# A graph network kernel on one core: the order of work at the borders between its layers, and the place of the gathers in its last layer

## The chip, the cores and the metric

The kernel runs on one core of one Trainium2 chip. The metric is the device time of one execution in microseconds (us). Before the change it was 3712.14 us, the median of 3 runs (3709.14 to 3714.44).

## The reference

There are N = 100000 nodes with 64 features and E = 25000 edges (sorted by target) with 32 features. Cut to what matters:

```python
h = relu(layernorm(x))
x = x + L0(h)                    # one message pass, two dense layers
h = relu(layernorm(x))           # the input of the five layers
for l in range(5):
    n = leaky(h @ W1[l] + b1[l]) @ W2[l] + b2[l]
    e = leaky(edge_attr @ We1[l] + be1[l]) @ We2[l] + be2[l]
    agg = segment_sum(n[src] * e * dot_scale[l], dst)
    h = layernorm(h + agg * res_w[l]) * ln_g[l] + ln_b[l]
x = x + h
```

A node that is no target of an edge gets no sum, so its way through the five layers needs only its own row.

## The kernel before

**Stages.** `setup_edges`, `first_sums` and `first_mlp` prepare edges, compute the edge terms `e` of all layers into `e_d`, and make the x of the first message pass in `x1_d`. This takes the first 1200 us. Then `layers` runs the five layers; the change is in it alone.

**Tiles.** The edges are cut into 25 bodies (`BODIES`) of 1024 edges, 8 per partition (`ET = 8`). In a layer every body is worked on once. Its state tile `ST[:, w]` (one of 4 buffers) has 16 rows of 64 features for a partition: 8 of the edges' sources and 8 of their targets. The states of the targets (the dense half) are loaded whole from `st_d` by `load_state`, a DMA of 512 KB on SP's queue; then `look` on POOL overwrites the source half by 8 indirect DMAs (gathers, 128 rows each). TensorE transposes both halves (`turn_src`, `turn_dst`), computes the hidden layer and the message (`up`, `down`), VectorE multiplies by the edge terms (`msg`), sums along the sorted edges (`scan`) and adds the sums (`add_sums`), TensorE turns the result back (`back_src`, `back_dst`), VectorE takes statistics (`stats_src`, `stats_dst`, `norm`, `norm_shifts`), and ScalarE writes the new states into `NS` (`apply_src`, `apply_dst`), which SP stores to `st_d` (`store_state`). A layer's gathers read what any body of the layer before stored. This is the edge path.

**The node path.** Layers 0 to 3 also carry a piece of work of the nodes without edges with each body: 1000 nodes, loaded by `load_nodes` into `XN`, taken through all five layers in a closed form: statistics and centring (`n_stats`, `n_moments`, `n_centre`), a transpose (`n_in`), products with prepared matrices (`n_pair`, `n_cross`), five dependent rounds of a VectorE step `n_v(q)` and a ScalarE step `n_s(q)`, then `n_coef` (TensorE, L1700), `n_coef_set` (ScalarE, L1831), `n_final` (TensorE, L1704 and L1706), `n_out` and `n_add` (VectorE, L1991 and L1996), and `store_nodes` to the output. The last layer has no node path; instead `gain_last` and `sum_last` add the result to the targets' x (loaded into `XD`, 2 buffers, by `load_targets`), and `scatter` on POOL writes these rows to the output by 8 indirect DMAs; `scattered_all` waits until they have landed and then lets SP load the next `XD`.

**Order.** Each engine has its own list of steps with the number of bodies that each is ahead: `(1, down)` in step c works on body c+1. `staged` writes a layer: for c from -top to 24 it calls the steps of the list in order, for all bodies that exist; most steps lie in a loop of 4, the last few are written out. `all_layers` puts layer 0, a loop over layers 1 to 3, and layer 4 one after another, with `begin(l)` between. An engine works strictly in this order, and so does SP with its waits and DMA issues. `begin` on VectorE waits for the states and copies the layer's weights into `wcur` (L2005); `begin` on POOL waits for that copy before its first gather indices, and before the last layer also for all node stores (`on_out`), since `scatter` writes over rows of the same output.

At a layer's start POOL's gathers wait for the dense half of their body, which SP asks for in the new layer, after all state stores of the old one have landed. In the last layer POOL's list is:

```python
[(4, idx), (1, last_idx), (0, scatter), (3, look), (0, scattered_all)]
```

At the start of `layers`, SP first gives every counting semaphore a credit (L1494, 86 increments), waits for VectorE's memsets, and stores dummy data 4 times to `xd_d`, twice to `st_d` and twice to the output, with a wait behind each (L1498, L1501, L1503), so that the semaphores of these stores begin at 16. POOL's first gather waits for the first of these stores.

## Time and profile before

| | |
|---|---|
| median of 3 runs | 3712.14 us |
| the profiled execution | 3720.06 us |
| its span, first to last instruction | 3718.3 us |
| mean granted TensorE clock | 0.822 |
| busy: TensorE, VectorE, ScalarE, POOL | 66%, 66%, 54%, 55% |
| the chain that ended last, by engine | DVE 21%, PE 15%, ACT 13%, issue 10%, POOL 4%, DMA 3% |

The profiled execution took 1.76 us more than its span, which is start and end, and 7.9 us more than the median. Differences between traces are therefore read against 3720.06 and carried over to the median. Times in rows are us from the span's start. An entry in square brackets at a row's end is the time that the engine was idle before it and what released it; "issue" means nothing that the profile shows.

### The profile page before, as it was taken

The page shows a single profiled execution, that of the slowest core. Times are in us where ns is not written, and L with a number is a line of the kernel's source. Part 1 is how long each engine was busy: PE and PEld are TensorE (multiplying, and loading weights), DVE is VectorE, ACT ScalarE, POOL GpSimd, SP SyncE. Part 2 cuts the span into 40 slices and gives each one's busy share as a digit, 9 for nine tenths or more (in the row PEclk, how much of TensorE's full clock was granted, in tenths as well). Part 3 has the DMA queues.
Part 4 walks back from the last instruction along what each step waited for, and adds up shares of the span by engine and source line. Part 5 has one row for each costly group of instructions (what it writes and reads, how often), then busy time and mean ns, then how long its engine had stood idle before and what let it go on. Part 6 is the DMA issues. An engine that isn't in the chain of part 4 may idle for free.

```text
span 3718.3 us, 56392 instructions
## 1 busy us (share of the span) xinstructions
PE 2457.9 (66%) x11786; PEld 1312.0 (35%) x11786; DVE 2471.9 (66%) x9881; ACT 2004.3 (54%) x5224; POOL 2062.5 (55%) x2017
## 2 busy tenths in 40 slices
PE   3776777666998366667587775787757775444433
PEld 2433344332443133333244442444434443111111
DVE  3656666665777378878599995989869996322322
ACT  0222222224666388888477884877758785222222
POOL 3477777750000777776255543555355552777776
PEclk9988888878999578888799997999879997555555
DMA  7644454436775233333333332333233332111210
GB/s 285 194 122 116 120 138 120 118 82 200 253 255 197 82 115 117 128 120 113 105 103 121 115 101 89 111 113 121 84 99 121 121 112 98 60 57 59 64 54 22
DMA packets 285728, 446.50 MB, mean 120 GB/s; under 512 B 111955, under 2 KB 122551, under 8 KB 283444
## 3 DMA queue, kind: packets, MB, share of 16 engines
q1 hardware_dynamic: 191480, 374.78, 30.4%
q0 software_dynamic: 80000, 36.56, 6.4%
q10 hardware_dynamic: 14096, 33.75, 2.4%
q14 instruction: 133, 1.09, 0.1%
q8 instruction: 19, 0.31, 0.0%
HBM read 267.98 MB, written 202.86 MB: 127 GB/s over the span
## 4 chain that ended last, share of the span: by engine, by line
DVE 21%; PE 15%; ACT 13%; issue 10%; POOL 4%; DMA 3%; DVEq 0%; POOLq 0%; ACTq 0%; SPq 0%
DVE ly_WT L1964 6%; ACT ly_NS L1787 4%; ACT ly_NS L1779 3%; PE banks L1631 3%; DVE ly_t_st L1918 3%; POOL ly_X L1562 2%; POOL ly_ST L1575 2%; DVE ly_tn_st L1946 2%; PE banks L1706 2%; DMA ly_ST<-st_d,ly_gi 2%; PE bank L1661 2%; DVE ly_WT L1982 2%; ACT ly_ST L1766 1%; PE banks L1638 1%; PE banks L1612 1%
## 5 line engine op out<-in xcount | busy, mean ns | idle before, releaser
L1575 POOL DMA_INDIRECT ly_ST<-st_d,ly_gi x800 | 864.5, 1081 | 586.4 <-issue 306.4
L1562 POOL DMA_INDIRECT ly_X<-x_d,ly_gi x400 | 413.6, 1034 | 127.7 <-issue 127.4
L858 POOL DMA_INDIRECT agg_d<-fs_sums,fs_addi x200 | 330.8, 1654 | 148.6 <-issue 70.1
L1964 DVE TENSOR_REDUCE ly_WT<-ly_SQ 125x10 f32<-125x640 f32 x400 | 325.0, 812 | 119.7 <-ACT ly_SQ L1808 118.6
L1631 PE MATMUL banks<-ly_XT,wcur 64*128 64x512 f32 x500 | 184.0, 821 | 223.1 <-ACT ly_XDT L1744 223.1
L1684 PE MATMUL banks<-rhs,ly_TT 64*125 64x320 f32 x1600 | 329.9, 516 | 0.0
L1612 PE MATMUL banks<-ident,ly_ST 128*128 128x128 f32 x500 | 104.1, 346 | 296.7 <-DMA ly_ST<-st_d,ly_gi 272.5
L1918 DVE BATCH_NORM_STATS2 ly_t_st<-bank 128x6 f32<-128x64 f32 x1000 | 143.1, 215 | 223.2 <-PE bank L1661 223.1
L1808 ACT ACTIVATE ly_SQ<-banks 125x640 f32<-125x640 f32 x400 | 276.8, 693 | 22.9 <-PE banks L1684 19.8
L864 POOL DMA_INDIRECT flags<-in_x_dram,fs_gi x200 | 214.4, 1072 | 69.2 <-issue 50.2
L1779 ACT ACTIVATE ly_NS<-bank,ly_t_nb,ly_t_rs 128x64 f32<-128x64 f32 x800 | 248.7, 443 | 0.0
L1787 ACT ACTIVATE ly_NS<-bank,ly_t_nb,ly_t_rs 128x64 f32<-128x64 f32 x800 | 245.9, 406 | 0.0
L1586 POOL DMA_INDIRECT out_dram<-ly_XD,ly_li x200 | 198.3, 991 | 72.4 <-issue 65.0
L1887 DVE SCALAR_TENSOR_TENSOR ly_MSG<-banks,wcur,ly_E 128x512 f32<-128x512 f32 x125 | 93.8, 750 | 182.6 <-PE banks L1640 182.5
L1555 POOL COPY ly_gi<-srci 128x8 int32 (+1 forms) x25 | 6.0, 241 | 361.0 <-SPq L1494 360.9
L1183 PE MATMUL bank<-eat,wall 64*128 64x512 f32 x150 | 106.9, 799 | 147.1 <-ACT fs_E L911 147.1
L1638 PE MATMUL banks<-ly_XT,wcur 128*128 128x512 f32 x250 | 173.7, 783 | 41.0 <-ACT ly_HB L1749 33.8
L1684 PEld LDWEIGHTS banks<-rhs,ly_TT 64*125 64x125 f32 x1600 | 157.3, 211 | 123.0 <-issue 104.5
L1739 ACT ACTIVATE ly_XT<-banks,wcur 128x512 f32<-128x512 f32 x25 | 19.5, 778 | 330.3 <-PE banks L1612 307.5
L1612 PEld LDWEIGHTS banks<-ident,ly_ST 128*128 128x128 f32 x500 | 78.4, 181 | 337.3 <-DMA ly_ST<-st_d,ly_gi 310.9
L1749 ACT ACTIVATE ly_HB<-banks,wcur 128x1024 f32<-128x1024 f32 x125 | 139.3, 1114 | 86.8 <-PE banks L1631 86.8
L1704 PE MATMUL banks<-wrow,ly_SST 48*125 48x512 f32 x200 | 122.8, 696 | 83.4 <-ACT ly_SST L1831 83.4
(348 smaller groups left out, 6487.0 us busy)
## 6 DMA issues: line engine op xcount, KB each, us to landing
ly_ST<-st_d SPq DMA_DIRECT2D x100, 512.0 KB, 5.7
st_d<-ly_NS SPq DMA_DIRECT2D x77, 512.0 KB, 6.2
e_d<-fs_E SPq DMA_DIRECT2D x125, 256.0 KB
ly_E<-e_d SPq DMA_DIRECT2D x125, 256.0 KB, 8.1
st_d<-ly_NS SPq DMA_DIRECT2D x25, 1024.0 KB, 7.3
out_dram<-ly_ON SPq DMA_DIRECT2D x102, 250.0 KB
agg_d<-flags ACTq DMA_DIRECT2D x16, 1566.5 KB, 30.3
ly_XN<-x_d SPq DMA_DIRECT2D x100, 250.0 KB
```

The source lines that it names most:

```text
L858: pool.indirect_dma_start(out=agg_d, out_offset=bass.IndirectOffsetOnAxis(ap=addi[:, b.u, k:k + 1], axis=0), in_=sums[:, b.u, k, :], in_of ...
L864: pool.indirect_dma_start(out=G[:, b.w, k, :], out_offset=None, in_=x, in_offset=bass.IndirectOffsetOnAxis(ap=gi[:, b.w, k:k + 1], axis=0) ...
L1562: pool.indirect_dma_start(out=X1[:, b.w, k, :], out_offset=None, in_=x1_d, in_offset=bass.IndirectOffsetOnAxis(ap=gi[:, b.w, k:k + 1], axi ...
L1575: pool.indirect_dma_start(out=ST[:, b.w, k, :], out_offset=None, in_=st_rows, in_offset=bass.IndirectOffsetOnAxis(ap=gi[:, b.w, k:k + 1], ...
L1612: last = nc.tensor.transpose(IN[:, k * P:(k + 1) * P], ST[:, b.w, 2 * k:2 * k + 2, :].rearrange("p a f -> p (a f)"), ident[:])
L1631: last = nc.tensor.matmul(PS2[:, a * GRP:(a + 1) * GRP], wcur[a * F:(a + 1) * F, W1_C:W1_C + HID], XT[a * F:(a + 1) * F, b.u, :], start=Tr ...
L1684: last = nc.tensor.matmul(NODES[q % 2][0:CP, a * GRP:a * GRP + LEAD], TT[a * F:(a + 1) * F, b.w, q * CP:(q + 1) * CP], rhs[a * F:(a + 1) * ...
L1779: last = nc.scalar.activation(NS[:, b.u, ET + g, :], BACK_DST[:, g * F:(g + 1) * F], ACT.Identity, bias=t1["nb"][:, g:g + 1], scale=t1["rs ...
L1787: last = nc.scalar.activation(NS[:, b.u, g, :], BACK_SRC[:, g * F:(g + 1) * F], ACT.Identity, bias=t1["nb"][:, ET + g:ET + g + 1], scale=t ...
L1808: nc.scalar.activation(SQ[:, q % 2], NODES[q % 2][0:CP, :].rearrange("p (a c) -> p a c", a=2)[:, :, 0:LEAD], ACT.Square).then_inc(sn[f"sq{ ...
L1918: last = nc.vector.bn_stats(t1["st"][:, g, :], BACK_DST[:, g * F:(g + 1) * F])
L1964: nc.vector.tensor_reduce(WT[:, b.u, 2 * q:2 * q + 2, :, 0], SQ[:, q % 2].rearrange("p a (l f) -> p a l f", f=F), AX.X, ALU.add).then_inc( ...
```

## The change

Its four parts:

1. **Start.** The 8 dummy stores go; SP raises the 8 semaphores by 16 with plain increments, behind the 86 credits and before the wait for the memsets.
2. **Dense states and gathers at a border.** `load_ahead` on SP, in step 23 of a layer and ahead of `store_state` of body 23, waits for the last transpose of the layer and for the stores of the first four bodies, and loads the dense halves of bodies 0 to 3 of the next layer; `load_state` skips these four. The first `look` of a layer waits instead itself for all state stores. POOL's `begin` no longer waits for the new weights. The wait for the node stores before the last layer moves to `last_idx` of body 0.
3. **Closing order.** Steps 23 and 24 of layers 0 to 3 are replaced by lists `closing` on TensorE, ScalarE and VectorE, in which the edge path of body 24 comes before the node path of bodies 23 and 24. SP has no such list: its steps 23 and 24 keep `store_state`, `store_nodes`.
4. **Last layer.** POOL's list has `(3, look)` before `(0, scatter)`.

```diff
@@ staged
-    for c in range(count - turn * turns):
-        beside(c, turns, 0, count - turn * turns)
+    left = count - turn * turns
+    for c in range(left - 2 if tail else left):
+        beside(c, turns, 0, left)
+    if tail:
+        stages = tail
+        beside(left - 2, turns, 0, left)
@@ SP
+            for k in (*xd_out, *st_out, *on_out):
+                sp.sem_inc(k, 16)
             sp.wait_ge(cleared, 1)
-            for w in range(4):
-                sp.dma_start(xd_d[w * P:(w + 1) * P, :], ...).then_inc(xd_out[w], 16)
-                sp.wait_ge(xd_out[w], 16)
-            for u in (0, 1):
-                sp.dma_start(st_d[u * P:(u + 1) * P, :], ...).then_inc(st_out[u], 16)
-                sp.wait_ge(st_out[u], 16)
-                sp.dma_start(out[u * CHAIN:(u + 1) * CHAIN, :]..., ON[0:CP, u]).then_inc(on_out[u], 16)
-                sp.wait_ge(on_out[u], 16)
+            def load_ahead(b):
+                if not final_body(b):
+                    return
+                stored = [b.value(("first four", u), b.layer * (16 * ((BODIES + 1 - u) // 2)) + 16 * 3) for u in (0, 1)]
+                rows = [b.value(("rows", w), ((b.layer % 2) * BODIES + w) * P) for w in range(4)]
+                turned = b.now
+                wait_apart(sp, sp_passed, (s["dst_turned"], turned))
+                for u in (0, 1):
+                    wait_apart(sp, sp_passed, (st_out[u], stored[u]))
+                for w in range(4):
+                    sp.dma_start(ST[:, w]..., st_d[bass.ds(rows[w], P), :]).then_inc(st_in[w], 16)
             def load_state(b):
+                if isinstance(b.i, int) and b.i < 4:
+                    return
-                       [(4, load_ea), (4, load_nodes), (4, load_state), (0, store_state), (0, store_nodes)],
+                       [(4, load_ea), (4, load_nodes), (4, load_state), (1, load_ahead), (0, store_state), (0, store_nodes)],
@@ POOL
             def idx(b):
-                pool.wait_ge(s["src_turned"], b.oldest)
+                pool.wait_ge(s["src_turned"], b.prev if isinstance(b.i, int) and b.i == 0 else b.oldest)
             def look(b):
+                stored = [(st_out[u], ... all stores of the layer before ...) for u in (0, 1)]
+                wait_apart(pool, passed, (s["idx"], b.now), (st_in[b.w], b.in4(skip=1)),
+                           *(stored if isinstance(b.i, int) and b.i == 0 else ()))
             def last_idx(b):
+                if isinstance(b.i, int) and b.i == 0:
+                    for u in (0, 1):
+                        pool.wait_ge(on_out[u], 16 * (L - 1) * ((BODIES + 1 - u) // 2) + 16)
             def begin(l):
-                pool.wait_ge(weights, l + 1)
-                ... the wait for on_out ...
+                pool.wait_ge(weights, 1)
-                       [(4, idx), (1, last_idx), (0, scatter), (3, look), (0, scattered_all)])
+                       [(4, idx), (1, last_idx), (3, look), (0, scatter), (0, scattered_all)])
@@ TensorE
+            closing = [(1, down), (1, back_src), (1, join), (1, first_dst), (0, n_coef), (0, n_final), (1, n_cross), (1, n_coef), (1, n_final)]
@@ ScalarE
+            closing = [(0, apply_src), (0, apply_dst), (1, rstd(S2)), (1, apply_src), (1, apply_dst), (0, n_coef_set),
+                       (1, n_s(0)), (1, n_s(1)), (1, n_s(2)), (1, n_s(3)), (1, n_s(4)), (1, n_coef_set)]
@@ VectorE
+            closing = [(1, msg), (1, scan), (1, join), (1, add_sums), (1, stats_src), (1, stats_dst), (1, norm(S2)),
+                       (1, norm_shifts(...)), (0, n_out), (0, n_add), (1, n_v(0)), (1, n_cf),
+                       (1, n_v(1)), (1, n_v(2)), (1, n_v(3)), (1, n_v(4)), (1, n_out), (1, n_add)]
```

**ScalarE, the end of a layer.** Before, the last ten rows of ScalarE's layer 0 (`ly_SST` is `n_coef_set`, the two x8 rows are `apply_src` and `apply_dst`, `ly_LV` and `ly_SS` are the node rounds):

```order
L171 ACTIVATE ly_t_ln<-ly_t_var,epsc 128x16
L173 ACTIVATE ly_t_rs<-ly_t_ln 128x16
L1816 ACTIVATE ly_LV<-ly_RV 125x8
L1822 ACTIVATE ly_SS<-ly_LV 125x8
L1816 ACTIVATE ly_LV<-ly_RV 125x8
L1822 ACTIVATE ly_SS<-ly_LV 125x8
L1825 ACTIVATE ly_AL<-ly_LV 125x8
L1831 COPY ly_SST<-banks 48x125
L1787 ACTIVATE ly_NS<-bank,ly_t_nb,ly_t_rs 128x64 x8
L1779 ACTIVATE ly_NS<-bank,ly_t_nb,ly_t_rs 128x64 x8
```

Now the first ten rows of the two closing steps:

```order
L1803 ACTIVATE ly_NS<-bank,ly_t_nb,ly_t_rs 128x64 x8
L1795 ACTIVATE ly_NS<-bank,ly_t_nb,ly_t_rs 128x64 x8
L175 ACTIVATE ly_t_ln<-ly_t_var,epsc 128x16
L177 ACTIVATE ly_t_rs<-ly_t_ln 128x16
L1803 ACTIVATE ly_NS<-bank,ly_t_nb,ly_t_rs 128x64 x8
L1795 ACTIVATE ly_NS<-bank,ly_t_nb,ly_t_rs 128x64 x8
L1847 COPY ly_SST<-banks 48x125
L1834 ACTIVATE ly_LV<-ly_RV,eps2c 125x8
L1838 ACTIVATE ly_SS<-ly_LV 125x8
L1832 ACTIVATE ly_LV<-ly_RV 125x8
```

The states of body 24 (second pair of x8 rows) were the last thing on ScalarE; now the coefficients of bodies 23 and 24 and all node rounds of body 24 stand behind them.

**SP, the end of a middle layer.** Before, the stores of bodies 23 and 24 (each pair is `store_state` and `store_nodes`; ISA rows carry waits):

```order
L1534 ISA
L1534 DMA st_d<-ly_NS 128x1024
L1538 ISA
L1538 DMA out_dram<-ly_ON 125x512
L1532 REGISTER_ALU
L1534 ISA
L1534 DMA st_d<-ly_NS 128x1024
L1538 DMA out_dram<-ly_ON 125x512
```

Now, from the last of the four loads ahead on:

```order
L1519 ISA
L1519 DMA ly_ST<-st_d 128x1024
L1545 REGISTER_ALU
L1547 ISA
L1547 DMA st_d<-ly_NS 128x1024
L1551 ISA
L1551 DMA out_dram<-ly_ON 125x512
L1547 ISA
L1547 DMA st_d<-ly_NS 128x1024
L1551 DMA out_dram<-ly_ON 125x512
```

Four loads came in ahead; the order of the four stores is the same, so the store of body 24's states still stands behind the wait for body 23's node row.

**POOL, one step of the last layer.** Before (`out_dram` is `scatter`, the ISA at L1591 is the wait of `scattered_all`):

```order
L1586 DMA out_dram<-ly_XD,ly_li 100000x64 x8
L138 REGISTER_ALU
L138 ISA
L1575 DMA ly_ST<-st_d,ly_gi 128x64 x8
L1591 ISA
L1567 REGISTER_ALU
L1568 ISA
L1568 COPY ly_gi<-pidx 128x8
```

Now:

```order
L1590 DMA ly_ST<-st_d,ly_gi 128x64 x8
L142 REGISTER_ALU
L1604 DMA out_dram<-ly_XD,ly_li 100000x64 x8
L1609 ISA
L1580 REGISTER_ALU
L1581 ISA
L1581 COPY ly_gi<-pidx 128x8
```

`scattered_all` (L1609) stood behind the 8 gathers, with the scatters one block earlier; now it stands right behind the 8 scatters that it waits for.

## Rows read from the trace of the kernel before

**Rows 1.** Busy time by stretch: a middle layer, the last layer.
```profile
core 0: us, PE busy (x) PEld busy (x) DVE busy (x) ACT busy (x) POOL busy (x), PEclk, DMA share, GB/s
...
2400.00:2600.00 200.00, 159.00 (x805) 93.69 (x801) 180.84 (x725) 158.96 (x465) 108.55 (x111) 0.92 0.37 118
...
3400.00:3600.00 200.00, 80.80 (x198) 31.88 (x198) 59.25 (x183) 49.97 (x117) 156.43 (x166) 0.56 0.20 64
```
**Rows 2.** Waits, whole run: POOL's gathers of layer 0 (total us, times, longest us).
```profile
POOL ly_X L1562 <- issue: 127.4, 398, 9.6
```
**Rows 3.** Start of the layers: SP's credits (one line's view), POOL's first gather (timeline).
```profile
L1494 SPq EVENT_SEMAPHORE  x86: 17/17/17, 1202.2 to 1207.6; - x86
...
1214.11 1.09 POOL L1562 DMA_INDIRECT ly_X<-x_d,ly_gi  x1 [9.57 <-issue]
```
**Rows 4.** Timeline of the border from layer 1 to layer 2: start us, us, engine, line.
```profile
2248.39 0.17 DVE L1871 SCALAR_TENSOR_TENSOR ly_t_nb<-ly_t_tw,ly_t_rs 128x16 f32<-128x16 f32 x1 [0.75 <-ACT ly_t_rs L173]
...
2249.82 0.20 DVE L1979 TENSOR_TENSOR ly_SV<-ly_SS 125x40 f32<-125x40 f32 x1 [0.59 <-ACT ly_SS L1822]
...
2251.28 0.38 PE L1700 MATMUL banks<-ident,ly_SS 125*48 125x125 f32 x1 [7.03 <-ACT ly_SS L1822]
...
2251.85 2.45 ACT L1787 ACTIVATE ly_NS<-bank,ly_t_nb,ly_t_rs 128x64 f32<-128x64 f32 x8
...
2254.00 2.07 PE L1706 MATMUL banks<-rlast,ly_TT 128*125 128x128 f32 x8
...
2256.82 0.34 SPq L1534 DMA_DIRECT2D st_d<-ly_NS  x1
2256.92 0.69 DVE L1996 TENSOR_TENSOR ly_ON<-ly_ON,ly_XN 125x512 f32<-125x512 f32 x1
...
2259.16 0.48 SPq L1518 DMA_DIRECT2D ly_XN<-x_d  x1
...
2268.88 1.11 DVE L1946 BATCH_NORM_STATS2 ly_tn_st<-ly_XN 125x6 f32<-125x64 f32 x8 [7.02 <-DMA ly_XN<-x_d]
...
2270.83 1.44 POOL L1575 DMA_INDIRECT ly_ST<-st_d,ly_gi  x1 [8.27 <-DMA ly_ST<-st_d]
2271.50 1.09 PE L1670 MATMUL banks<-ident,ly_CT 125*128 125x125 f32 x4 [15.43 <-DVE ly_CT L1954]
...
2283.13 1.12 PE L1612 MATMUL banks<-ident,ly_ST 128*128 128x128 f32 x4 [10.54 <-DMA ly_ST<-st_d,ly_gi]
```
**Rows 5.** Landing of the store at 2256.82, and of the four `load_ea` from 1232.75 to 1235.24.
```profile
DMA to landing us min/median/max: 3.8/3.8/3.8
...
DMA to landing us min/median/max: 5.4/7.8/9.8
```
**Rows 6.** DMA issues, whole run: loads of `XD` and scatters, median us to landing last.
```profile
ly_XD<-xd_d SPq DMA_DIRECT2D x25, 256.0 KB, 2.6
...
out_dram<-ly_XD,ly_li POOLq DMA_INDIRECT x200, 2.2
```
**Rows 7.** Timeline of POOL in the last layer, with SP's last state store before it.
```profile
3138.99 0.34 SPq L1534 DMA_DIRECT2D st_d<-ly_NS  x1
...
3149.07 1.03 POOL L1575 DMA_INDIRECT ly_ST<-st_d,ly_gi  x1 [2.33 <-DMA ly_ST<-st_d]
...
3181.10 0.19 POOL L1581 COPY ly_li<-lasti 128x8 int32 x1
3189.32 1.03 POOL L1586 DMA_INDIRECT out_dram<-ly_XD,ly_li  x1 [8.02 <-issue]
...
3669.19 1.03 POOL L1586 DMA_INDIRECT out_dram<-ly_XD,ly_li  x1 [0.17 <-issue]
...
3686.04 0.99 POOL L1586 DMA_INDIRECT out_dram<-ly_XD,ly_li  x1 [5.26 <-DVE ly_XD L1941]
...
3698.28 0.98 POOL L1586 DMA_INDIRECT out_dram<-ly_XD,ly_li  x1 [2.16 <-DMA out_dram<-ly_XD,ly_li]
...
3707.28 0.98 POOL L1586 DMA_INDIRECT out_dram<-ly_XD,ly_li  x1 [0.30 <-issue]
```

More of the change, by code:

```diff
@@ L107, in in8, with staged @@
         return self.value(("in8", m), (self.j * (self.turn // 8) + self.c // 8 + 1) * (16 * m))
-def staged(eng, count, *stages, layer=0, turn=4):
+def staged(eng, count, *stages, layer=0, turn=4, tail=None):
     top = max(ahead for ahead, _ in stages)
@@ L1480, in once, with all_layers @@
             return b.value("once", b.layer + 1)
-        def all_layers(eng, begin, first, middle, last):
-            staged(eng, BODIES, *first, layer=0)
+        def all_layers(eng, begin, first, middle, last, tail=None):
+            staged(eng, BODIES, *first, layer=0, tail=tail)
             with eng.Fori(1, L - 1) as l:
                 begin(l)
-                staged(eng, BODIES, *middle, layer=l)
+                staged(eng, BODIES, *middle, layer=l, tail=tail)
             begin(L - 1)
@@ L1508, in load_ea @@
                 sp.dma_start(E2[:, b.w, :], e_d[bass.ds(b.layer * BODIES + b.i, 1)].rearrange("o p c -> (o p) c")).then_inc(ea_in[b.w], 16)
+            def load_ahead(b):
[8 more added lines that the diff above has]
+                for w in range(4):
+                    sp.dma_start(ST[:, w].rearrange("p g f -> p (g f)"), st_d[bass.ds(rows[w], P), :]).then_inc(st_in[w], 16)
             def load_state(b):
+                if isinstance(b.i, int) and b.i < 4:
+                    return
                 sp.wait_ge(s["dst_turned"], b.oldest)
@@ L1566, in idx @@
             def idx(b):
-                pool.wait_ge(s["src_turned"], b.oldest)
+                pool.wait_ge(s["src_turned"], b.prev if isinstance(b.i, int) and b.i == 0 else b.oldest)
                 nc.gpsimd.tensor_copy(gi[:, b.w, 0:ET], pidx[:, bass.ds((b.layer + 1) % 2, 1), bass.ds(b.i * ET, ET)].rearrange("p o k -> p (o k)")).then_inc(s["idx"], 1)
             def look(b):
-                wait_apart(pool, passed, (s["idx"], b.now), (st_in[b.w], b.in4(skip=1)))
+                stored = [(st_out[u], b.value(("layer stored", u), b.layer * (16 * ((BODIES + 1 - u) // 2)) + 16)) for u in (0, 1)]
+                wait_apart(pool, passed, (s["idx"], b.now), (st_in[b.w], b.in4(skip=1)),
+                           *(stored if isinstance(b.i, int) and b.i == 0 else ()))
                 for k in range(ET):
@@ L1719, in order @@
                         (1, first_dst), (2, n_pair(0)), (2, turn_dst), (2, n_pair(1)), (2, up), (2, n_pair(2)), (2, n_pair(3))]
-            all_layers(pe, begin, order(turn_first, True), order(turn_next, True), order(turn_next, False))
+            closing = [(1, down), (1, back_src), (1, join), (1, first_dst), (0, n_coef), (0, n_final), (1, n_cross), (1, n_coef), (1, n_final)]
+            all_layers(pe, begin, order(turn_first, True), order(turn_next, True), order(turn_next, False), tail=closing)
         @block.scalar
@@ L1843, in _ @@
                         (1, rstd(S2)), (2, xdt), (2, n_sq(1)), (1, n_s(3)), (2, hb), (3, enter(8, 12)), (2, n_sq(2)), (1, n_s(4)), (3, enter(12, S2)), (2, n_sq(3))]
-            all_layers(act, begin, entering, order(True), order(False))
+            closing = [(0, apply_src), (0, apply_dst), (1, rstd(S2)), (1, apply_src), (1, apply_dst), (0, n_coef_set),
+                       (1, n_s(0)), (1, n_s(1)), (1, n_s(2)), (1, n_s(3)), (1, n_s(4)), (1, n_coef_set)]
+            all_layers(act, begin, entering, order(True), order(False), tail=closing)
         @block.vector
@@ L2019, in _ @@
                          (1, n_v(4)), (2, n_red(2)), (3, n_centre), (2, n_red(3))]
+            closing = [(1, msg), (1, scan), (1, join), (1, add_sums), (1, stats_src), (1, stats_dst), (1, norm(S2)),
+                       (1, norm_shifts(lambda b: (s["src_done"], b.prev), S2)), (0, n_out), (0, n_add), (1, n_v(0)), (1, n_cf),
+                       (1, n_v(1)), (1, n_v(2)), (1, n_v(3)), (1, n_v(4)), (1, n_out), (1, n_add)]
             all_layers(dve, begin, entering, order([], []),
                        [(1, msg), (0, gain_last), (1, scan), (0, sum_last), (1, join), (1, add_sums), (1, stats_dst), (1, norm(ET)),
-                        (1, norm_shifts(lambda b: (sl["scaled"], b.at(1, L - 1)), ET)), (2, lambda b: None)])
+                        (1, norm_shifts(lambda b: (sl["scaled"], b.at(1, L - 1)), ET)), (2, lambda b: None)], tail=closing)
 _INS = ['x', 'src', 'dst', 'edge_attr_32', 'L0_gnn_W1', 'L0_gnn_b1', 'L0_gnn_W2', 'L0_gnn_b2', 'L1_gnn_W1',
```

10 lines of the change are left out of this document (2 added, 8 removed).

## The prediction

> **What bounds the kernel.** I read the busy time by stretch first, then the waits, then the timeline at the four places that the change touches.
>
> In a middle layer VectorE is busy 181 of 200 us and POOL 109; in the last layer POOL is busy 156 and VectorE 59 [rows 1]. POOL is never busier than that, because each of its indirect DMAs takes 1.0 us and is followed by 0.3 us of idle time, put down to "issue". In layer 0 all of POOL's idle time is of this kind: 127.4 us over 398 gathers, that is 0.3 each and once 9.6 [rows 2]. So layer 0 runs at the pace of POOL's stream from its first gather on, layers 1 to 3 at VectorE's with its partners, and the last layer again at POOL's, with 16 indirect DMAs a body: from the first scatter at 3189.32 to that of body 22 at 3669.19 it is 21.81 us a body [rows 7]. A shift at the start moves layer 0 whole, and so everything. At a border the question is what TensorE's first transpose of the new layer waits for (L1612). Before, that is the gather: at 2283.13, 25.5 us after the last node row (2257.61). The node path's first transpose ran at 2271.50 already [rows 4].
>
> **Part 1, the start.** POOL's first gather at 1214.11 waited 9.57 us for a dummy store. Now it waits for an increment that SP issues behind its 86 credits, which last until 1207.6 [rows 3]. A POOL DMA begins some 0.9 us after what releases it: the scatters land 2.2 us after their start [rows 6], and the block at 3698.28 began 3.15 us after the start of the last scatter before it, which was seven starts of 1.3 us behind 3686.04 [rows 7]. So the first gather comes at 1208.6: **-5.5 us**. The gathers then begin beside VectorE's memsets; no row shows the two together, so the other end is that nothing is gained, 0. The loads of edge terms and nodes come earlier too, where nobody waits.
>
> **Part 2 and 3, the borders into layers 1 to 3.** Two paths lead to the first transpose.
>
> The gather path. ScalarE applies body 24's shifts (`apply_src`) at 2251.85, 3.3 us after VectorE made them (2248.57), because the node coefficients stand ahead [rows 4]. Without node work between, VectorE's own chain is some 2.2 us shorter (`n_out` and `n_add` 0.69 each, the rest two small node steps). The states are thus ready 5.5 us earlier, at 2251.1. But SP's order is unchanged: the store of body 24's states is behind the store of body 23's node row, and that row now comes late. ScalarE reaches `n_coef_set` of 23 only at 2251.1; then 0.3, `n_final` 4.1 (twice 2.07, at the half clock that the rows show there and that TensorE, idle just as before, should have again), `n_out` and `n_add` 1.4: the row is ready at 2257.0, and the state store goes out at about 2257.6, 0.8 later than before. It lands in 3.8 [rows 5], POOL starts 0.9 later, at 2262.3 instead of 2270.83, and the first gathered tile is there 12.3 us on (2283.13 less 2270.83), at 2274.6.
>
> The node path. TensorE does `n_in` of body 0 before its first `turn_src`. `n_in` needs a load that SP issues behind the store of the last node row. That row now comes after a chain that used to run beside the edge path: from 2257.0 five rounds of `n_v` and `n_s` (the longest 1.46, from 2249.82 to 2251.28; 6.1 for all five), then what lay between the coefficients and the row, 6.3 (2251.28 to 2257.61). Row at 2269.5 instead of 2257.61: +11.9. From the row to the issue of the load 1.55. From the load's landing (2268.88) to the end of `n_in` 3.7 [rows 4]. The landing itself took 9.7 us before, beside 2 MB of dense states that are now loaded a body ahead. The nearest row is the start of the layers, where the same eight loads are issued together without them: the first kind landed in 5.4 at the least, 7.8 median [rows 5]. I take 6.5; the ends are 2.6 (a 256 KB load alone, [rows 6]) and 9.7. The transpose then comes at 2269.5 + 1.55 + 6.5 + 3.7 = 2281.3 instead of 2283.13: **-1.9 a border**, -5.6 for three (ends -17.3 and +4). The gathers, ready at 2274.6, wait. The new copy of weights (0.6 us) is hidden behind the same load, and the four loads ahead beside step 23, where the DMA queues are a third busy [rows 1].
>
> By the Trainium skill ("DMA: Bandwidth & Descriptors", Anatomy of one DMA) a DMA takes about 2.0 us plus its bytes at 436 GB/s, so an estimate by that page for the edge and node loads together, 0.5 MB, is 3.2 us; three borders would then give -15.5. The row for eight such loads says 5.4 to 9.8, and I go by the row.
>
> **Part 2, the border into the last layer.** No node path here. State store at 3139.8 (0.8 later), landing 3.4, POOL at 3144.1 instead of 3149.07: -5.0. The wait for node stores, now after two blocks of gathers, should be over by then (row at 3151.7, gathers until 3165).
>
> **Part 4, the last layer.** Three things change on POOL [rows 7].
> - The idle 8.02 us before the first scatter, with the gathers of body 3 behind it, goes: these now fill it.
> - `scattered_all` now stands directly behind the scatters. It used to have 10.5 us of gathers between, and the landing (2.2 us, [rows 6]) was hidden. Its bare price is in the rows once: before the last block POOL was idle 2.16 us, where 0.30 is usual, so 1.86; the next block began 3.15 us after the start of the last scatter (3695.13) instead of 1.3. In the new place two index copies (0.13 each) follow behind the landing, while the gap between gathers and scatters loses its copies, 0.18: **e = 2.0 us a body** (ends 1.7 and 2.4). The period is 23.8.
> - The tail: after the last gathers (body 24) there are four blocks of scatters instead of three. Each follows the one before by 12.3 (12.24 in the rows).
>
> Sum: the first gather at 3144.1, body 3's 32.4 later as before (3149.07 to 3181.10 and a copy) at 3176.5, body 24's 21 periods later at 3676.5, scatters of body 21 at +11.2, those of 24 at +36.9 more, end of POOL +10.0: 3734.6 instead of 3708.26: **+26.4** (19.5 to 35.6), the border's -5.0 within.
>
> **Sum:** -5.5 - 5.6 + 26.4 = +15.3 on 3720.06, 3735.4 for the profiled execution; carried to the median of the runs, 3712.14 + 15.3 = 3727.4. Ends of all terms: -3.3 and +39.6.
>
> **Rivals.**
> - *Faster: the landing is hidden.* If POOL's queue runs far enough ahead, or the wait is over when it is reached, e = 0. The last layer is then the sum of its blocks: 3687 instead of 3708.26, -21.3, and in all -32.4: 3679.7. It decides from e below 1.3. For it: POOL's idle times say "issue" nearly everywhere. Against: the 2.16 us named "DMA out_dram". Chance 0.10.
> - *The node load is quick.* At 2.6 to 3.2 us, as the page's rule has it, the borders give -15.5 to -17.3 and the sum is +5.4 to +3.6: 3716 to 3717.5. A resolvable difference starts at 0.2%, 7.4 us (about what a measurement of this kernel can tell), so this is no change. Chance 0.12.
> - *The gather path bounds.* If the node chain is not put back by 11.9 but by 3 or less (rounds overlapping with the edge path), the transposes come at 2274.6: -8.5 a border, sum -4.7: 3707.4. Against it: ScalarE's list puts all five rounds behind `apply_dst`. Chance 0.08.
> - *The node load is as slow as before* (9.7): the borders cost 1.3 each, +4: 3737. Chance 0.14.
>
> **Numbers.** Forecast 0.56. Slower: the forecast, less its lower fringe, and the slow load, 0.67. Within 0.2%: the quick load, most of the gather path and that fringe, 0.20. Faster: the hidden landing and a little of the gather path, 0.13. The range 3704 to 3742 leaves out the hidden landing and the outermost combinations of the ends.
>
> **What would show it.** The first `x_d` gather near 1208.6. At each border: the last state store a little later, not earlier, relative to the end of the gathers; the first gathers of the new layer 4.7 us behind it; TensorE's L1612 released by the node path and not by the gathered tile. In the last layer POOL idle 2 us before every block of gathers, period 23.8, no 8 us gap before the first scatter. The forecast is wrong if that period stays under 22.5 or if the first transposes of layers 1 to 3 come over 6 us sooner after the last gathers of the layer before.

## The result, and the profile after

The changed kernel takes 3739.24 us (median of 4 runs, 3736.28 to 3741.17), the kernel before 3713.29 beside it: a ratio of 1.0072, 95% interval 1.0056 to 1.0088, 0.7% slower. The profiled execution took 3740.94 us (span 3739.1) against 3720.06 (3718.3), +20.9.

**Start.** Two lines, of one line's view and of the timeline: SP's credits, POOL's first gather.

```profile
L1498 SPq EVENT_SEMAPHORE  x86: 17/17/17, 1204.3 to 1209.7; - x86
...
1210.68 1.09 POOL L1575 DMA_INDIRECT ly_X<-x_d,ly_gi  x1 [4.09 <-issue]
```

The credits begin 2.1 us later in this execution than in [rows 3], for nothing that the change touches. Counted from them, the first gather comes 6.4 us on instead of 11.9: -5.5. The same two numbers stand in every trace: 6.4 us in the eight kernels with part 1, 11.9 in the four without it. When the credits begin differs by up to 7.8 us between traces (1200.98 to 1208.77), by what the stages ahead of them took.

**The border from layer 1 to layer 2**, the timeline with the same columns as [rows 4] (the first line is the transpose of the last body of layer 1; in the kernel before that one stood at 2226.24):

```profile
2217.38 0.60 PE L1626 MATMUL banks<-ident,ly_ST 128*128 128x128 f32 x4
...
2236.32 0.17 DVE L1890 SCALAR_TENSOR_TENSOR ly_t_nb<-ly_t_tw,ly_t_rs 128x16 f32<-128x16 f32 x1 [0.75 <-ACT ly_t_rs L177]
2236.61 2.48 ACT L1803 ACTIVATE ly_NS<-bank,ly_t_nb,ly_t_rs 128x64 f32<-128x64 f32 x8 [0.39 <-DVE ly_t_nb L1890]
...
2241.25 0.30 ACT L1847 COPY ly_SST<-banks 48x125 f32<-48x125 f32 x1
...
2247.41 0.31 SPq L1551 DMA_DIRECT2D out_dram<-ly_ON  x1
2247.97 0.34 SPq L1547 DMA_DIRECT2D st_d<-ly_NS  x1
2253.77 1.02 POOL L1590 DMA_INDIRECT ly_ST<-st_d,ly_gi  x1 [34.70 <-DMA st_d<-ly_NS]
2259.59 0.28 SPq L1551 DMA_DIRECT2D out_dram<-ly_ON  x1
2260.54 0.37 SPq L1506 DMA_DIRECT2D ly_E<-e_d  x1
2261.11 0.31 SPq L1531 DMA_DIRECT2D ly_XN<-x_d  x1
2270.00 1.11 DVE L1965 BATCH_NORM_STATS2 ly_tn_st<-ly_XN 125x6 f32<-125x64 f32 x8 [7.11 <-DMA ly_XN<-x_d]
...
2272.63 1.09 PE L1684 MATMUL banks<-ident,ly_CT 125*128 125x125 f32 x4 [14.63 <-DVE ly_CT L1973]
2273.52 1.06 PE L1626 MATMUL banks<-ident,ly_ST 128*128 128x128 f32 x4
```

Read it from the end. The first transpose (L1626) follows `n_in` (L1684) without idle time, so the node path bounds it; in [rows 4] `n_in` began 11.6 us before it, and the transpose waited for the gathered tile. The gathers start at 2253.77; the last of body 0's eight, issued at 2263.36, lands 6.8 us later, at 2270.1, still 3.4 us ahead of the transpose. On the node path stand the last node row (2259.59) and the 8.9 us from the nodes' load to their first reader. From VectorE's last shifts (2236.32) to the first transpose it is 37.2 us, in [rows 4] (2248.39 to 2283.13) 34.7. What the border gains lies ahead of it: from the last transpose of the old layer to those shifts 18.9 us instead of 22.2. In sum 56.1 us against 56.9. The border into layer 1 takes 53.8 us (56.2 before), the one into layer 3 55.0 (56.0).

**The last layer**, timeline of POOL: the gathers' end, the first scatter, the last scatter of body 0; then one body in the steady state; then the last gathers and the tail:

```profile
3131.30 1.02 POOL L1590 DMA_INDIRECT ly_ST<-st_d,ly_gi  x1 [33.70 <-DMA st_d<-ly_NS]
...
3163.69 1.03 POOL L1590 DMA_INDIRECT ly_ST<-st_d,ly_gi  x1 [0.15 <-issue]
...
3175.34 1.02 POOL L1604 DMA_INDIRECT out_dram<-ly_XD,ly_li  x1 [0.69 <-issue]
...
3209.22 0.98 POOL L1604 DMA_INDIRECT out_dram<-ly_XD,ly_li  x1 [0.30 <-issue]
3211.73 0.19 POOL L1581 COPY ly_gi<-pidx 128x8 int32 x1 [1.52 <-DMA out_dram<-ly_XD,ly_li]
3211.93 0.19 POOL L1599 COPY ly_li<-lasti 128x8 int32 x1
3212.96 1.07 POOL L1590 DMA_INDIRECT ly_ST<-st_d,ly_gi  x1 [0.84 <-issue]
...
3669.33 1.07 POOL L1590 DMA_INDIRECT ly_ST<-st_d,ly_gi  x1 [0.72 <-issue]
...
3705.79 0.99 POOL L1604 DMA_INDIRECT out_dram<-ly_XD,ly_li  x1 [0.68 <-POOL ly_li L1599]
3718.41 0.98 POOL L1604 DMA_INDIRECT out_dram<-ly_XD,ly_li  x1 [2.16 <-DMA out_dram<-ly_XD,ly_li]
```

The 8.02 us ahead of the first scatter [rows 7] are gone (0.69 is left), and in each body a hole has come: from the start of the last scatter to the next gather 3.74 us. From 3163.69 to 3669.33 it is 21 bodies, 24.08 each instead of 21.81. POOL's waits in the last layer (columns: total us, times, longest us) name it, and the busy time by stretch shows it against [rows 1], where POOL was busy 156.43 of 200 us:

```profile
POOL ly_gi L1581 <- DMA out_dram<-ly_XD,ly_li: 31.2, 20, 1.9
...
3400.00:3600.00 200.00, 72.57 (x184) 28.27 (x182) 52.46 (x162) 47.88 (x113) 140.82 (x151) 0.59 0.19 57
```

**Where the 20.1 us at POOL's end come from** (3728.4 against 3708.26): +2.1 earlier stages, -5.5 start, -9.1 from the first gather to the first transpose of layer 3, -5.2 from there to the first gather of the last layer, +37.9 in the last layer (597.1 us from its first gather against 559.2).

### The profile page after: what moved, and what is told of

Same layout as the page of the kernel before. It is cut to its first block, busy times and chain, and to the rows that moved or that the text cites. A ratio compares the mean times of both kernels' runs of the same rounds, so it can differ in the third digit from the quotient of the medians.

```text
span 3739.1 us, 56431 instructions
## 1 busy us (share of the span) xinstructions
PE 2466.4 (66%) x11786; PEld 1319.7 (35%) x11786; DVE 2473.1 (66%) x9881; ACT 2004.8 (54%) x5224; POOL 2074.1 (55%) x2017
## 4 chain that ended last, share of the span: by engine, by line
DVE 21%; ACT 13%; issue 12%; PE 9%; POOL 9%; DMA 2%; POOLq 0%; DVEq 0%; ACTq 0%; SPq 0%
DVE ly_WT L1983 6%; POOL out_dram L1604 4%; ACT ly_NS L1803 4%; ACT ly_NS L1795 3%; DVE ly_t_st L1937 3%; POOL ly_ST L1590 2%; PE banks L1720 2%; POOL ly_X L1575 2%; DVE ly_tn_st L1965 2%; PE banks L1718 2%; DVE ly_WT L2001 2%; ACT ly_ST L1782 2%; PE banks L1645 2%; DMA out_dram<-ly_XD,ly_li 1%; DVE ly_CT L1973 1%
## 5 line engine op out<-in xcount | busy, mean ns | idle before, releaser
L1626 PE MATMUL banks<-ident,ly_ST 128*128 128x128 f32 x500 | 104.3, 347 | 271.8 <-DMA ly_ST<-st_d,ly_gi 259.3
L1626 PEld LDWEIGHTS banks<-ident,ly_ST 128*128 128x128 f32 x500 | 79.7, 183 | 311.2 <-DMA ly_ST<-st_d,ly_gi 293.2
```

## The experiments

All compared with the kernel before on the same chip; ratios and intervals are against it. Its median was 3715.3 us beside pool_order_alone, pool_order_undone, landing_hidden and closing_undone, 3716.6 beside start_alone, store_first, nodes_first and best, and 3714.9 beside closing_alone and ahead_alone. The changed kernel ran beside none of them, only beside a kernel before of 3713.3. What is called below or above the changed kernel is thus a difference of medians from different occasions, between which the kernel before moved by up to 3.3 us; the stretches of the traces say where it lies.

### 1. The last layer's order

**pool_order_alone**: the kernel before with

```
-                       [(4, idx), (1, last_idx), (0, scatter), (3, look), (0, scattered_all)])
+                       [(4, idx), (1, last_idx), (3, look), (0, scatter), (0, scattered_all)])
```

> The kernel before, with part 4 alone: on POOL in the last layer the gathers of a body stand ahead of the scatters. My theory: every body then waits bare for its scatters' landing. Between the first gather and the end the last layer took 559.2 us before (3149.07 to 3708.26) and 597.1 us in the changed kernel (3131.30 to 3728.4), so this kernel is 37.9 us slower than before: 3751 us, period of the last layer 24.1 us. Rival A, the landing is hidden and the slowdown of the changed kernel comes from its borders or its new waits: the 8 us gap ahead of the first scatter goes and little is added, about 17 to 21 us faster than before, 3692 to 3696 us. Rival B, the bare wait needs the earlier dense loads of part 2 to appear: within 5 us of before.

Measured: 3751.83 us (3748.17 to 3756.49, 4 runs), ratio 1.0100, interval 1.0082 to 1.0117. From its first gather on, the last layer takes 607.0 us, before 569.2 (both to the end of the span), and its period is 24.04. POOL's waits in its last layer:

```profile
POOL ly_gi L1568 <- DMA out_dram<-ly_XD,ly_li: 31.3, 20, 1.9
```

The same 20 waits of the same length as in the changed kernel. Part 4 alone costs 36.5 us, and needs no other part for it.

**pool_order_undone**: the changed kernel with the line turned back.

> The changed kernel with the old order of POOL in the last layer (scatters, then gathers, then the wait). My theory: the last layer takes its old 559.2 us from the first gather again, instead of 597.1, and start and borders keep what they gained: 3739.2 - 37.9 = 3701 us, 12 us faster than before; period of the last layer 21.8 us, idle gap of some 8 us ahead of the first scatter. Rival, start and borders gave nothing and the 26 us of loss come half from elsewhere: 3713 us or more.

Measured: 3703.60 us (3695.38 to 3705.96), ratio 0.9963, interval 0.9950 to 0.9977. The row of scatter waits is gone; the longest wait that is left in front of a scatter:

```profile
POOL out_dram L1604 <- issue: 67.9, 198, 11.0
```

The 11.0 us are the gap ahead of the first scatter, 8.02 before. With it goes a later start of what the scatter waits for: the layer's first transpose stands 15.2 us behind the first gather (3127.26 to 3142.41), before 11.4. The changed kernel has this too, 14.9 us (3131.30 to 3146.17). There the landings of body 0's eight gathers in the last layer, the first four and then the second four (view of the gathers' line), are:

```profile
DMA to landing us min/median/max: 2.1/2.3/2.5
...
DMA to landing us min/median/max: 5.1/5.3/5.7
```

The second four (3136.56 to 3140.99) run beside SP's store of the last node row and its first loads of the new layer (3137.22 to 3139.68). In closing_undone, where that row goes out before the first gather, it is 11.4 us again. Without part 4 the change is a gain of 0.4%.

### 2. Is it the landing or the order?

**landing_hidden**: the order of the changed kernel, with the wait moved. POOL waits for the scatters of the body before, behind a block of gathers. The first four bodies of POOL's last layer are written out instead of looped, so that every wait has a positive value.

```
-            def scattered_all(b):
-                pool.wait_ge(scattered[b.u], b.in2(ET, skip=L - 1))
-                pool.sem_inc(sl["gone"], 1)
+            def scattered_before(b):
+                if isinstance(b.i, int) and b.i == 0:
+                    return
+                pool.wait_ge(scattered[(b.c - 1) % 2], b.value("one before", (b.j * 2 + (b.c - 1) // 2 + 1) * (16 * ET)))
+                pool.sem_inc(sl["gone"], 1)
+            def scattered_last(b):
+                if final_body(b):
+                    pool.wait_ge(scattered[b.u], b.in2(ET, skip=L - 1))
-                       [(4, idx), (1, last_idx), (3, look), (0, scatter), (0, scattered_all)])
+                       [(4, idx), (1, last_idx), (3, look), (0, scattered_before), (0, scatter), (0, scattered_last)], peel=1)
```

> The changed kernel, but POOL waits in the last layer for the scatters of the body before, ahead of its own scatters and behind a block of gathers, instead of for its own at once. The order of all DMAs is that of the changed kernel. My theory: the 2.27 us a body are the bare landing with the restart of POOL behind it; they go in the 21 bodies that have gathers and stay in the four blocks of the tail: 3739.2 - 47.7 = 3691.5 us, period 21.8 us. Rival, the order itself costs them (gathers and scatters side by side in the queue, or the scatters' inputs coming late): period stays at 24 us and the time at 3739 us. In between: the wait goes but XD's load, now released a block of gathers later, is late for the scatters.

Measured: 3687.31 us (3684.26 to 3691.38), ratio 0.9921, interval 0.9904 to 0.9938. Timeline of POOL in its last layer:

```profile
3401.19 0.98 POOL L1604 DMA_INDIRECT out_dram<-ly_XD,ly_li  x1 [0.30 <-issue]
3402.17 0.21 POOL L1581 COPY ly_gi<-pidx 128x8 int32 x1
...
3402.65 1.07 POOL L1590 DMA_INDIRECT ly_ST<-st_d,ly_gi  x1 [0.15 <-issue]
...
3413.86 1.02 POOL L1604 DMA_INDIRECT out_dram<-ly_XD,ly_li  x1 [0.30 <-issue]
...
3424.40 1.07 POOL L1590 DMA_INDIRECT ly_ST<-st_d,ly_gi  x1 [0.15 <-issue]
```

From the last scatter to the next gather 1.46 us instead of 3.74: the whole 2.28 were the bare wait. The period of this body is 21.75, over 21 bodies 21.85 (before 21.83, changed 24.08, each from the first gather of body 3 to that of body 24). The scatters and gathers stand in the order of the changed kernel, so the order itself costs nothing. From the first gather of the last layer to the end of the span it takes 561.7 us (3128.01 to 3689.7), the changed kernel 607.8, the kernel before 569.2: with the landing hidden the new order gains 7.5 us, about the 8.02 us gap that it removes. Against pool_order_undone, whose gap is 11.0 us, it is 11.7 (573.4). Of the 51.9 us between the medians only 46.1 lie in the last layer; the stretch ahead of it is no part of the edit (1916.2 us from layer 0's first gather to the last layer's, changed 1920.6).

### 3. The closing lists

**closing_undone**: the changed kernel with `tail=closing` taken away on TensorE, ScalarE and VectorE.

> The changed kernel without part 3: the last two steps of a layer keep the usual order on TensorE, ScalarE and VectorE. My theory: the closing lists put the last node row back by some 12 us behind the states, and the next layer's first transpose waits for that row's way round (store, load of nodes, n_in), so they cost what the gather path could give. Without them the last row comes beside the edge path again and the gather path bounds at each border: first transposes of layers 1 to 3 some 5 to 6 us earlier than in the changed kernel, 17 us in all, 3722 us. Rival A, the node load's landing bounds in both cases or the states come later by as much: 3739 us, no change. Rival B, the closing lists are what makes the borders gain at all (the states are ready 5.5 us later without them): 3749 us or more.

Measured: 3720.56 us (3711.69 to 3725.75, 10 runs), ratio 1.0013, interval 1.0003 to 1.0023; 18.7 us below the changed kernel. Timeline of its second border:

```profile
2215.10 1.06 PE L1626 MATMUL banks<-ident,ly_ST 128*128 128x128 f32 x4
...
2236.03 0.18 DVE L1890 SCALAR_TENSOR_TENSOR ly_t_nb<-ly_t_tw,ly_t_rs 128x16 f32<-128x16 f32 x1 [0.75 <-ACT ly_t_rs L177]
...
2244.46 0.34 SPq L1547 DMA_DIRECT2D st_d<-ly_NS  x1
2245.28 0.28 SPq L1551 DMA_DIRECT2D out_dram<-ly_ON  x1
...
2249.13 1.27 POOL L1590 DMA_INDIRECT ly_ST<-st_d,ly_gi  x1 [32.35 <-DMA st_d<-ly_NS]
...
2257.87 1.09 PE L1684 MATMUL banks<-ident,ly_CT 125*128 125x125 f32 x4 [14.17 <-DVE ly_CT L1973]
2263.73 1.12 PE L1626 MATMUL banks<-ident,ly_ST 128*128 128x128 f32 x4 [4.76 <-DMA ly_ST<-st_d,ly_gi]
```

The shifts come 2 us later behind the last transpose than with the closing lists (20.9 against 18.9), but the state store goes out 8.4 us after them instead of 11.7, and the last node row 9.3 us after them instead of 23.3. The transpose waits for the gathered tile again. From last to first transpose 48.6 us; changed 56.1, before 56.9. At the three borders it is 3.1, 7.5 and 5.7 us less than in the changed kernel, and the last layer's first gather comes 2.1 us sooner behind the last transpose: 18.4 in all, as the medians have it. The closing lists bring the states' computation forward and hold back both stores that the next layer needs.

**closing_alone**: the kernel before with part 3 alone.

> The kernel before with part 3 alone: the closing lists of TensorE, ScalarE and VectorE for a layer's last two steps. My theory: they put the last node row back by 11.9 us. Without part 2, SP's first dense load of states stands behind the store of that row (at the second border before: row stored at 2257.64, nodes loaded at 2259.16, states at 2260.90, first gather 2270.83), so states, gathers and first transposes all come 11.9 us later at each of the four borders: 48 us slower than before, 3763 us. Rival A, in the changed kernel the closing lists cost only 18.7 us, and they cost the same here: 3734 us. Rival B, here they do what they are for, the states are ready sooner and the borders gain: 3710 us or less.

Measured: 3752.72 us (3746.30 to 3757.48), ratio 1.0104, interval 1.0086 to 1.0122; 37.8 us slower, where I expected 48. Timeline of its second border:

```profile
2234.24 0.60 PE L1616 MATMUL banks<-ident,ly_ST 128*128 128x128 f32 x4
...
2264.85 0.34 SPq L1538 DMA_DIRECT2D st_d<-ly_NS  x1
2276.42 0.28 SPq L1542 DMA_DIRECT2D out_dram<-ly_ON  x1
2277.95 0.31 SPq L1522 DMA_DIRECT2D ly_XN<-x_d  x1
2278.70 0.34 SPq L1518 DMA_DIRECT2D ly_ST<-st_d  x1
2287.76 1.34 POOL L1579 DMA_INDIRECT ly_ST<-st_d,ly_gi  x1 [7.57 <-DMA ly_ST<-st_d]
...
2300.38 1.11 PE L1616 MATMUL banks<-ident,ly_ST 128*128 128x128 f32 x4 [10.94 <-DMA ly_ST<-st_d,ly_gi]
```

The mechanism is as expected: SP stands at the last node row, and the dense load of the states behind it. The row comes 42.2 us after the last transpose instead of 31.4 (2226.24 to 2257.64): 10.8 later, where I had 11.9. SP's way from the row to the states' load is 1.0 us shorter and their landing 0.9. The border is 66.1 us, 9.3 longer than before, and the four together are 39.3 longer. Part 3 in a kernel without part 2 is a loss of 1%.

**ahead_alone**: the kernel before with part 2 alone.

> The kernel before with part 2 alone: the first four dense loads of a layer's states a body ahead, and the gathers of a layer waiting for the state stores only. My theory: the parts add up where they lie in different places. closing_undone (parts 1, 2 and 4) was 5.3 us slower than before; start_alone 3.8 faster; pool_order_alone 36.5 slower. So part 2 alone is worth 5.3 + 3.8 - 36.5 = -27.4 us, 3689 us where before is 3716. Rival: part 2 alone has the last layer's order of before with its wait for the first scatter's inputs, and what the last border gains is lost there: 3697 us or more.

Measured: 3688.21 us (3683.45 to 3694.66), ratio 0.9932, interval 0.9912 to 0.9951; 26.7 us faster, expected 27.4. This is the part of the change that works. Its borders are about those of closing_undone (50.0, 50.4 and 49.1 us into layers 1 to 3, there 50.7, 48.6 and 49.3), its last layer that of before (568.8 us from the first gather on, before 569.2).

### 4. The smaller terms

**start_alone**: the kernel before with

```
-            sp.wait_ge(cleared, 1)
-            for w in range(4):
...
-                sp.wait_ge(on_out[u], 16)
+            for k in (*xd_out, *st_out, *on_out):
+                sp.sem_inc(k, 16)
+            sp.wait_ge(cleared, 1)
```

> The kernel before with part 1 alone: the credits for the three stores' semaphores are increments instead of eight dummy stores at the start. My theory: the first gather comes 5.5 us sooner after the start of the layers' phase, and layer 0 is POOL's stream: about 5.5 us faster than before, 3709.8 us where before is 3715.3. Rival: the gathers run beside VectorE's first memsets or layer 0 waits elsewhere, and nothing is gained: 3715 us.

Measured: 3712.74 us (3706.78 to 3715.01, 12 runs), ratio 0.9987, interval 0.9978 to 0.9995: 3.8 us by the medians, and 1.9 to 8.2 by the interval.

```profile
1212.46 1.09 POOL L1556 DMA_INDIRECT ly_X<-x_d,ly_gi  x1 [4.10 <-issue]
```

POOL's idle time in front of the first gather is 4.10 us instead of 9.57 [rows 3], in every kernel with part 1.

**store_first**: the changed kernel with another end of SP's list in layers 0 to 3, so that body 24's state store does not stand behind body 23's row.

```
+                       tail=[(1, load_ahead), (0, store_any), (1, store_any), (0, store_nodes), (1, store_nodes)])
```

> The changed kernel with SP's last two steps of a layer reordered: the store of body 24's states no longer stands behind the store of body 23's node row. My theory: the first gathers of a new layer come some 5.5 us sooner (state store at 2242 instead of 2248 in the second border), but the first transposes of layers 1 to 3 stay where they are, because they wait for the last node row's way round; only the last border, which has no node path and leads into a layer at POOL's pace, gains: 5.5 us, 3733.7 us. Rival: the gathers bound at all four borders: some 5 us each, 3719 us.

Measured: 3733.23 us (3728.16 to 3738.28), ratio 1.0041, interval 1.0025 to 1.0057; 6.0 us below the changed kernel, where 5.5 was expected for the last border alone. In the traces the last layer's first gather comes 27.9 us behind the last transpose instead of 35.2, 7.4 sooner, while the stretch from it to the end is 607.8 us in both. Second border:

```profile
2249.40 0.36 SPq L1547 DMA_DIRECT2D st_d<-ly_NS  x1
...
2253.02 1.03 POOL L1594 DMA_INDIRECT ly_ST<-st_d,ly_gi  x1 [26.20 <-DMA st_d<-ly_NS]
...
2268.88 0.29 SPq L1531 DMA_DIRECT2D ly_XN<-x_d  x1
...
2276.64 1.11 DVE L1969 BATCH_NORM_STATS2 ly_tn_st<-ly_XN 125x6 f32<-125x64 f32 x8 [6.00 <-DMA ly_XN<-x_d]
...
2279.27 1.09 PE L1688 MATMUL banks<-ident,ly_CT 125*128 125x125 f32 x4 [13.50 <-DVE ly_CT L1977]
2280.16 1.06 PE L1630 MATMUL banks<-ident,ly_ST 128*128 128x128 f32 x4
```

The gathers now start 15.9 us before the nodes' load; in the changed kernel it was 7.3. The transpose still follows `n_in` at once. A gather path that is 8.5 us quicker gives next to nothing where the node path bounds: the three borders are 54.0, 55.0 and 53.8 us, in the changed kernel 53.8, 56.1 and 55.0.

**nodes_first**: `(4, load_nodes)` ahead of `(4, load_ea)` in SP's list for layers 1 to 3.

> The changed kernel with SP's load of nodes ahead of the load of edge terms in layers 1 to 3, to see what the 8.9 us are that body 0's nodes take from issue to their first reader (2261.11 to 2270.00 at the second border). Theory A, a load's own fixed cost bounds it: the nodes are issued 0.57 us sooner and read 0.57 us sooner, still 8.9 us after issue; the time falls by 1.7 us, which one look can't show. Theory B, the eight loads of 2 MB share the engines and the early ones wait for each other's bytes: with 250 KB instead of 506 KB in front, the nodes are read 1.5 us or more sooner after their issue (7.4 us or less).

Measured: 3739.60 us in a single execution, so the time itself decides nothing here. From the nodes' issue to their first reader it is 7.44, 7.09 and 7.06 us at the three borders; in the changed kernel 8.12, 8.89 and 7.67, and in landing_hidden and pool_order_undone, whose borders are the same, 7.98, 7.84 and 7.71, and 8.08, 8.00 and 7.17. So it falls by 0.7 on average, though one of these nine lies among the three. From the store of the last node row to the first transpose it is 11.5 to 11.6 us at the three borders, and 12.2 to 13.9 at those nine: 1.3 less, of which the earlier issue is 0.57. The bytes in front count for something, which speaks against theory A, but less than theory B had: most of the 7 us stays when the load is first in line. What makes it up (a fixed cost, or the loads that are issued behind it within 5 us) was not taken apart by a run, but the traces show one thing about these loads. Three stretches of the busy time by stretch (the last two columns are the mean busy share of the 16 DMA engines and GB/s): a node row's store in the kernel before, the end of the four node loads in the changed kernel, and body 24's state store in store_first:

```profile
2246.50:2249.00 2.50, 0.00 (x0) 0.00 (x0) 1.58 (x11) 0.95 (x4) 0.00 (x0) 0.50 0.30 91
...
2268.00:2272.00 4.00, 0.00 (x0) 0.00 (x0) 1.90 (x14) 0.00 (x0) 3.08 (x4) 0.50 0.35 120
...
2250.40:2251.40 1.00, 1.00 (x3) 0.04 (x1) 0.00 (x0) 0.00 (x0) 0.00 (x0) 0.50 1.04 422
```

The state store is cut over 128 partitions and keeps all engines busy (the share can come out slightly above 1); what moves node rows is cut over 125 partitions, and while a row's store runs alone (first line) the share is about that of 5 of 16 engines, 0.31; in the second line POOL's gathers run beside the loads. So, as far as these shares tell, the node loads queue behind each other, and behind the last node row's store, on a part of the engines. That a cut over 128 or 112 partitions would shorten the way round is not shown: no run tried it.

### 5. What beats both

**best**: closing_undone with landing_hidden's wait.

> The changed kernel without the closing lists (as in closing_undone) and with the scatters' landing hidden (as in landing_hidden). My theory: the two gains lie in different places and add up. From the changed kernel -18.7 us measured for the one and -51.9 for the other: 3739.2 - 70.6 = 3668.6 us, 1.3% below before. Rival: with the states ready earlier the last layer's first scatter or some load becomes late and takes part of it back: 3675 us or more.

Measured: 3677.33 us (3676.57 to 3677.95), ratio 0.9894, interval 0.9879 to 0.9908: 1.1% faster than before, 62 us below the changed kernel. I had expected 8.7 us more. By the number the rival fits, by the place it does not: the last layer takes 559.8 us (3115.66 to 3675.5), 1.9 less than in landing_hidden. What the traces have against the changed kernel is -48.0 us in the last layer, -20.1 from layer 0's first gather to the last layer's (1900.5 us against 1920.6; closing_undone has 1899.1, ahead_alone 1900.0), and +4.5 ahead of it: layer 0's first gather stands at 1215.19, in the changed kernel's trace at 1210.68, because the stages before took longer. Together -63.6 where I had -70.6: the last layer gives 3.9 us less than the 51.9, of which 5.8 had lain outside the last layer; the borders give 1.4 more; the later start, which is no part of the edits, takes 4.5. The parts also add up from the other side: ahead_alone -26.7, start_alone -3.8, and -9.0 in the last layer by the new order with the landing hidden (559.8 against ahead_alone's 568.8) make -39.5, and best is 39.2 us below the kernel before.

## Why the prediction was right, and where its sizes were off

The direction, the cause and the range held: a small gain at the start and the borders, a larger loss in the last layer by a bare wait. The median came at 3739.24 instead of 3727.4, 2.8 us inside the upper end of the range, and the profiled execution at 3740.94 instead of 3735.4. That the second is closer is in part luck: the last layer cost 6.5 us more than forecast, and 5.4 us of scatter inside layers 0 to 3 went the other way.

- **Start, -5.5**: the traces show -5.5 from the credits to the first gather; start_alone's 3.8 agrees within its interval.
- **Borders into layers 1 to 3, -1.9 each by the node path.** The named bound is right: L1626 stands behind L1684 without a wait, and store_first shows that the gathers have slack. The chain of the last node row came out as forecast: its store is 23.3 us behind the shifts. Behind the shifts I had 35.1 us to the transpose and it took 37.2: the landing of the nodes was 8.9 and not 6.5 (8.2 on average of three borders). Ahead of the shifts I had a gain of 2.2, from `n_out` and `n_add` and two small steps; it was 3.2. The border comes out at -0.8 (56.1 against 56.9), the one into layer 3 at -1.0, the one into layer 1 at -2.4 (53.8 against 56.2). Together -4.2 where I had -5.6.
- **What I had not counted**: between two borders layers 0 to 3 took 0.4, 2.6, 1.9 and 0.5 us less than in the profile before (the last transpose of layer 1 comes 381.7 us after its first, before 384.3). In pool_order_alone, whose layers 1 to 3 are those of before, it is 380.3, in start_alone 383.6. So this is scatter between executions, and no gain of the change.
- **The node load is quick** (0.12) fell. The prediction had priced it by the Trainium skill ("DMA: Bandwidth & Descriptors", Anatomy of one DMA), whose 2.0 us plus bytes at 436 GB/s is a fit for one DMA on GpSimd's path; an estimate by it for the edge and node loads together is 3.2 us. At the borders the trace disagrees: 7.7 to 8.9 us to the first reader, and 7.1 to 7.4 even with the node load first in line. For `XD`'s loads, which go out with at most two others close behind, it agrees, though SP issues them: 256 KB land in 2.6 us in the median [rows 6], where the estimate by the page is 2.6 too. What does not hold here is to read the figure as the landing of the first two of eight loads that go out within 6 us.
- **The last border, -5.0**: from the last transpose of layer 3 to the first gather of the last layer it is 35.2 us instead of 39.9, -4.7; the 5.2 of the account above hold 0.5 from inside layer 3. The closeness is two misses that cancel. The state store did not go out 0.8 us later behind the last transpose but 0.3 sooner, and from it to the first gather it took 5.7 us where I had 4.3 (at the other borders 5.8 where I had 4.7, since the node row's store goes out 0.56 us ahead of it).
- **The last layer, e = 2.0 a body.** This is the term that was mis-sized: 2.27. I had taken 1.86 from the tail's row, 0.26 for the two copies less 0.18, and rounded 1.94 to 2.0. The rows show 1.52 us idle ahead of the copies, where landing_hidden has none, and 0.84 ahead of the gathers behind them, where it has 0.15: 2.21, and the rest is the spacing of the copies. The tail's wait has no copies behind it and shows only its 2.16 less 0.30. Over 21 bodies that is 5.7 us; the tail took 59.1 us from the last gathers, where I had 58.1. From the first gather to POOL's end it is thus +37.9 instead of +31.4.
- **The hidden landing** (0.10) fell with pool_order_alone and landing_hidden, and **the gather path bounds** (0.08) with L1626 behind L1684. The slow node load (0.14) was nearest in the landing, 8.2 of its 9.7.

From +15.3 to the +20.1 of POOL's end: +6.5 in the last layer, +1.4 at the borders into layers 1 to 3, +0.3 at the last; and what belongs to no part, +2.1 from the earlier stages and -5.4 inside layers 0 to 3. What the medians add over the profiled execution (+26 against +21) is within what single executions of one kernel differ by: 5 us among the four of the changed kernel, 11.9 among the 17 of the kernel before beside best.

The parts by themselves, against before: start -3.8, dense states ahead -26.7, closing lists +37.8 without part 2 and +18.7 with it (changed kernel less closing_undone), last layer's order +36.5, or -7.5 to -9.0 from its first gather on once the landing is hidden.

## What to carry to other kernels

A wait for one's own DMAs is free only as long as a block of other work stands between them and the wait. Whoever moves that block must move the wait too, here by one body, and in the last layer that turned a loss of some 38 us into a gain of 7.5. When two streams share a border, "critical one first" helps only if the next stage does not need the other one's last result by a longer way round (store, queue, load, first step): measure both ways from the same event and look which ends last, before and after. And test the parts of a change one by one: one part here was worth more than the whole.

## What the runs showed of the hardware

- A restart of POOL behind a bare wait costs more than the wait. After the scatters' landing the index copy starts 2.51 us behind the start of the last scatter, and the first indirect DMA behind two copies of 0.19 us is another 1.23 us on; with the wait over when it is reached, the same way takes 1.46 us in all instead of 3.74.
- A transfer over 125 partitions (250 KB, node rows) shows a busy share of the 16 DMA engines of 0.30 at 91 GB/s while it runs alone, which is about 5 engines; one over 128 partitions (512 KB, states) shows 1.04 at 422 GB/s, which is all of them.
- A state store with no other transfer near it releases POOL's first gather 3.6 us later (store_first, 2249.40 to 2253.02); with a node row's store 0.56 us ahead of it, 5.8 us (changed kernel, 2247.97 to 2253.77); with the row's store 0.8 us behind it, 3.9 us at the last border of closing_undone and 4.7 us at its second, where loads follow as well (2244.46 to 2249.13).
- In the changed kernel's last layer the first four indirect gathers of 128 rows land 2.1 to 2.5 us after their start, with nothing beside them; the next four, beside the last node row's store and SP's loads of edge terms, 5.1 to 5.7 us.
- Beside this, in landing_hidden's last layer two gathers of each block from body 7 on take 1.12 to 1.31 and 1.42 to 1.43 us instead of 1.00. They start 4 and 5.5 us into the block, behind SP's load of `XD` (0.9 us into it) and, up to body 22, two more loads; that the loads cause it was not tried.
